# Subtracting x ahead of the fold of y, and joining the two halves of the last product

### What does this kernel compute?

```python
def reference(x, Wff, Wbyp, W_exp):          # x: 32 x 32 x 16 x 16
    v = group_norm(x, 16)
    y = pad(relu(conv3x3(v, Wff)), 1)         # to 32 x 32 x 18 x 18
    flat_x, fy = v.reshape(32, 8192), y.reshape(32, 10368)
    for _ in range(5):
        r = flat_x - fy @ W_exp.T             # W_exp: 8192 x 10368, f32
        e = sqrt(sum(r * r))
        fy = fy + 0.01 * (r / e) @ W_exp
    return x + inner(fy) + conv1x1(v, Wbyp)
```

### Which lines change?

The matmul that subtracts x leaves `product1` and becomes `minus_x`, which is called for the next slab just before `fold_y` of the present one; the first step of a pass calls it for its own slab too. The wait for x's transfer moves with it. The two halves of `product2_last`, which stood after chunks 4 and 6, are now one call after chunk 4. The last step of a pass gets a function of its own, as it has no next slab. All counts of work stay as they were.

```diff
--- before.py
+++ after.py
@@ -513,18 +513,21 @@
                                             x_shift[:, b0:b0 + CONV_IMAGES, H:H + HW], start=True, stop=True)
                 last.then_inc(byp_psum, 1)
 
-            def product1(S, n, b, parity, x_loads=None, s_of=None):
+            def minus_x(b, parity, x_loads=None):
+
+                if b is None:
+                    pe.wait_ge(x_kept_landed, 16)
+                    x = x_kept
+                else:
+                    pe.wait_ge(x_landed[b], x_loads * 16)
+                    x = x_rows[:, b]
+                rows = xs_of(b) * Q
+                nc.tensor.matmul(y_bank[parity][0:B, 0:rows], minus_fold[:, :], x[:, 0:rows], start=True, stop=False)
+
+            def product1(S, n, b, parity, s_of=None):
 
                 rows = xs_of(b) * Q
                 y, turned = y_bank[parity][:, 0:rows], wT[:, SLOT_AT[slot_of(n, parity)]:]
-                if n == 0:
-                    if b is None:
-                        pe.wait_ge(x_kept_landed, 16)
-                        x = x_kept
-                    else:
-                        pe.wait_ge(x_landed[b], x_loads * 16)
-                        x = x_rows[:, b]
-                    nc.tensor.matmul(y[0:B], minus_fold[:, :], x[:, 0:rows], start=True, stop=False)
                 pe.wait_ge(t_ready, S * CHUNKS + (n + 1))
                 for block in range(CHUNK_AT[n], CHUNK_AT[n + 1]):
                     k, i = block % QUADS, block - CHUNK_AT[n]
@@ -577,23 +580,32 @@
                 if x == xs - 1:
                     last.then_inc(last_done, 1)
 
-            def step(S, b, parity, before, x_loads=None, first=False):
+            def step(S, b, parity, before, after, x_loads=None, first=False):
 
                 xs = xs_of(before)
                 for n in range(CHUNKS):
-                    product1(S, n, b, parity, x_loads, s_of=S - 1 if n == 0 else None)
+                    product1(S, n, b, parity, s_of=S - 1 if n == 0 else None)
                     if n < 2:
                         product2(before, range(n * xs // 2, (n + 1) * xs // 2), first)
                     elif n == 4:
-                        product2_last(before, range(xs // 2), first)
-                    elif n == 6:
-                        product2_last(before, range(xs // 2, xs), first)
+                        product2_last(before, range(xs), first)
+                minus_x(after, 1 - parity, x_loads)
                 fold_y(S, b, parity)
 
+            def last_step(S):
+                for n in range(CHUNKS):
+                    product1(S, n, 1, 0, s_of=S - 1 if n == 0 else None)
+                    if n < 2:
+                        product2(0, range(n * XS // 2, (n + 1) * XS // 2), False)
+                    elif n == 4:
+                        product2_last(0, range(XS), False)
+
             def first_step(p):
+                minus_x(0, 0, loads_before(p, 0))
                 for n in range(CHUNKS):
                     pe.wait_ge(f_ready, p * 6 + (PIECE_OF[n] + 1))
-                    product1(p * STEPS, n, 0, 0, loads_before(p, 0))
+                    product1(p * STEPS, n, 0, 0)
+                minus_x(1, 1, loads_before(p, 0))
                 fold_y(p * STEPS, 0, 0)
 
             def pass_end(p):
@@ -631,13 +643,14 @@
                 for _ in range(2 * FILL[p]):
                     pe.wait_ge(consts, 1)
                 first_step(p)
-                step(S + 1, 1, 1, 0, loads_before(p, 0), first=True)
-                step(S + 2, None, 0, 1)
-                step(S + 3, 0, 1, None, loads_before(p, 1))
+                step(S + 1, 1, 1, 0, None, first=True)
+                step(S + 2, None, 0, 1, 0, loads_before(p, 1))
+                step(S + 3, 0, 1, None, 1, loads_before(p, 1))
                 with pe.Fori(1, SLABS // 2 - 1) as i:
                     for j in range(2):
-                        step(i * 2 + (S + 2 + j), 1 - j, j, j, i + (loads_before(p, 0) + j))
-                step(S + SLABS, 1, 0, 0, loads_before(p, LOADS))
+                        step(i * 2 + (S + 2 + j), 1 - j, j, j, j, i + (loads_before(p, 1)))
+                last_step(S + SLABS)
+                fold_y(S + SLABS, 1, 0)
                 pass_end(p)
```

### What did one profiled run look like?

The page is one execution under the profiler, slowest core; times in us unless marked ns, Lnnn a source line. Parts: engine busy times, 40 slices in busy tenths (PEclk is TensorE's granted clock), DMA queues, the critical chain, the costliest instruction groups (busy, mean ns, idle before and its releaser), DMA issues.

```text
span 4296.9 us, 188933 instructions
## 1 busy us (share of the span) xinstructions
PE 4048.4 (94%) x87698; PEld 2292.4 (53%) x87698; DVE 3796.0 (88%) x2473; ACT 207.7 (5%) x656; POOL 6.6 (0%) x14
## 2 busy tenths in 40 slices
PE   3999999989999999799999998999999989999998
PEld 1555555555555555455555554555555545555554
DVE  4899999989999999699999998999999879999997
ACT  0000000000000000000000000000000000000000
POOL 0000000000000000000000000000000000000000
PEclk9999999999999999899999999999999999999999
DMA  8999999958999999389999994999999759999997
GB/s 286 375 419 417 419 418 417 419 206 351 419 418 418 419 417 419 146 351 418 419 417 419 418 400 163 414 418 419 418 418 419 310 206 411 419 418 417 419 417 289
DMA packets 193627, 1632.90 MB, mean 380 GB/s; under 512 B 23552, under 2 KB 36192, under 8 KB 89184
## 3 DMA queue, kind: packets, MB, share of 16 engines
q1 hardware_dynamic: 176304, 1616.98, 91.0%
q10 hardware_dynamic: 17200, 13.98, 1.4%
HBM read 1626.40 MB, written 4.47 MB: 380 GB/s over the span
## 4 chain that ended last, share of the span: by engine, by line
PE 92%; DVE 3%; issue 3%; ACT 2%; DMA 0%; POOL 0%; ACTq 0%; POOLq 0%; DVEq 0%
PE bank L534 36%; PE bank L559 33%; PE bank L573 15%; PE bank L546 5%; DVE wT L403 2%; PE bank L527 2%; ACT y_sb L332 2%; DVE fT L460 0%; DVE wT L449 0%; PE bank L505 0%; DMA slab<-f_scratch 0%; PE bank L611 0%; ACTq L318 0%; DVE sT L423 0%; DVE fT L417 0%
## 5 line engine op out<-in xcount | busy, mean ns | idle before, releaser
L403 DVE STREAM_TRANSPOSE wT<-slab 128x1536 f32<-128x1536 f32 (+2 forms) x2150 | 3629.7, 1748 | 186.6 <-PE bank L534 184.6
L534 PE MATMUL bank<-wT,fT 128*32 128x192 f32 (+1 forms) x34830 | 1776.3, 330 | 31.9 <-DVE fT L460 21.4
L534 PEld LDWEIGHTS bank<-wT,fT 128*32 128x32 f32 x34830 | 1128.5, 110 | 822.3 <-DVE wT L403 278.7
L559 PE MATMUL bank<-slab,sT 32*32 32x512 f32 x40960 | 1464.4, 598 | 13.9 <-issue 10.5
L559 PEld LDWEIGHTS bank<-slab,sT 32*32 32x32 f32 x40960 | 600.9, 103 | 620.3 <-issue 507.7
L573 PE MATMUL bank<-slab,sT 64*64 64x256 f32 (+1 forms) x10240 | 715.0, 398 | 0.0
L573 PEld LDWEIGHTS bank<-slab,sT 64*64 64x64 f32 x10240 | 416.7, 132 | 210.9 <-issue 131.7
L423 DVE STREAM_TRANSPOSE sT<-bank 128x384 f32<-128x384 f32 (+1 forms) x215 | 124.6, 580 | 217.9 <-PE bank L546 217.3
L546 PE MATMUL bank<-y_sb,fold_to 128*128 128x192 f32 (+1 forms) x860 | 197.0, 352 | 90.3 <-ACT y_sb L332 90.3
L332 ACT ACTIVATE y_sb<-bank 128x192 f32<-128x192 f32 (+1 forms) x215 | 71.0, 330 | 3608.5 <-PE bank L534 3608.5
L546 PEld LDWEIGHTS bank<-y_sb,fold_to 128*128 128x128 f32 x860 | 133.8, 189 | 170.8 <-ACT y_sb L332 170.8
(11 more groups left out here) (48 smaller groups left out, 58.7 us busy)
## 6 DMA issues: line engine op xcount, KB each, us to landing
slab<-w_pieces SPq DMA_DIRECT2D x808, 1536.0 KB, 12.7
slab<-w_left SPq DMA_DIRECT2D x202, 864.0 KB, 13.2
slab<-w_right SPq DMA_DIRECT2D x202, 768.0 KB, 14.5
x_rows<-xn_scratch ACTq DMA_DIRECT2D x202, 24.0 KB, 5.3
slab<-kept_pieces SPq DMA_DIRECT2D x4, 1024.0 KB, 25.6
slab<-xn_scratch ACTq DMA_DIRECT2D x3, 1024.0 KB, 12.7
f_scratch<-slab ACTq DMA_DIRECT2D x16, 81.0 KB, 1.9
slab<-f_scratch ACTq DMA_DIRECT2D x4, 324.0 KB, 5.4
```

The costliest lines, as they stand in the source:

```text
L403: nc.vector.transpose(to, of).then_inc(t_ready, 1)
L534: done = nc.tensor.matmul(y[k * B:(k + 1) * B], fT[:, block * B:(block + 1) * B], turned[:, i * rows:(i + 1) * rows], start=(0 < block < Q ...
L559: last = nc.tensor.matmul(g_bank[q][n * B:(n + 1) * B, :], sT[rows, at:at + B], piece_of(b, n)[rows, x * BANK:(x + 1) * BANK], start=first ...
```

### How fast was the old version?

| | |
|---|---|
| median of 3 runs | 4299.79 us (4296.21 to 4300.3) |
| profiled execution | 4298.73 us, span 4296.9 us |
| TensorE matmul busy | 4048.4 us, 94% |
| VectorE busy | 3796.0 us, 88% |
| DMA | 1632.90 MB, mean 380 GB/s over the span |
| one steady step, fold start to fold start | 1557.33 to 1576.43 us, 19.10 us |
| wait of the load queue for `product2` | 2563.2 us in 200 waits |
| VectorE's waits for main pieces | 1.8 us in 5 waits |

### What happened to the run time?

Run time went down by 1.1%.

The changed kernel takes 4251.01 us (4248.93 to 4252.47) against 4299.0 us for the kernel before in the same series: a ratio of 0.9889, with an interval of 0.9872 to 0.9906.

What follows compares the result with a forecast made beforehand. The prediction took the transfers to bound a step at some 19.0 us. First four steps (2 us), last step (0.5 us) and lag (about 1 us) gave 3.5 us per pass, 17 us in five: 4283 us, range 4260 to 4300.

Steps and rivals of the forecast that it cites:

- the move of x: Chunk 0 of product1: x's matmul costs about 0.33 us; ahead of the fold nearly all of it is saved.
- two changes of shape: TensorE, last product joined: about 0.2 us per switch of shape, partly overlapped; two go, some 0.3 us saved per step.
- the pace of the transfers: Repeated step: the transfers set a floor of some 19.0 us, hardly below what the step takes now.
- the first steps: First four steps of a pass, before loads run without a break: 4 x 0.5 = 2 us saved.
- the last one: Last step of a pass: 0.5 us saved.
- 1 us of lag: Each pass: about 1 us by which TensorE was behind the transfers, counted as saved.
- 0.5 us of TensorE time per step: TensorE in each step: about 0.5 us saved in all, which over 215 steps would be 107 us.
- the transfers cap the gain: About 38 consecutive loads per pass can't go faster, so most of TensorE's 107 us doesn't reach the end.
- this wait: Last block of chunk 0: waiting for sT may give back 0.1 us of the saving.
- The way to a slower kernel: Repeated step: new instruction order stalls issue or chunk 9, 0.1 us in 200 steps, 4320 us; chance of slower 0.08.

### Why was the prediction wrong?

**The main cause of the gain is the join of the last product's two halves.** With the join alone the kernel took 4252.5 us, with the whole change 4251.0, with the move of x alone 4297.1, and before 4299. In a repeated step the way from chunk 2 to the copy of y went from 9.23 to 8.95 us: 48 matmuls in a row took 3.06 us instead of 2 x 1.60, and chunks 5 to 9 in a row saved the other 0.14. The forecast of some 0.3 us for two changes of shape that go was right. The Trainium skill says on its page "TensorEngine Tiling (Array Packing)", in Key Properties, that changing the tiling mode drains TensorE; the chunks and the last product use different shapes (128x32 and 64x64), and the 0.28 us for two changes fewer agree that a change costs time, some 0.14 us; the draining itself shows in no row.

**The step that failed: the pace of the transfers.** The forecast was that a step can't fall below some 19.0 us, hardly below the 19.10 it took, so that only the first steps, the last one and 1 us of lag would count: 3.5 us per pass. The repeated steps were thus put at next to nothing. Measured, 9.5 us came off each pass on average, 7.6 of them in its 36 repeated steps, which went from 19.10 to 18.89 us on average; the transfers' pace is 18.90 us at 422 to 423 GB/s. A row of the kernel before already said so: at 422 GB/s, the rate early in a pass, the 7.99 MB of a step take 18.93 us, 0.17 less than 19.10, which over some 38 steps is 6.5 us per pass. With that term the sum is 10.0 us per pass and some 4249 us; that this is so near the measured time is in part luck, as most of the other terms rest on 0.5 us of TensorE time per step, where 0.28 were gained. The term was rounded away, because the DMA engines' share of 1.01 in the steady step was taken for the limit itself. It wasn't: with 5.6% fewer bytes to load, the kernel before took the same time (4300.9 against 4299.0 us), so TensorE's chain had set the 19.10 us, and the 418 GB/s were its demand. The Trainium skill's page "Perfetto Trace Analysis", section Roofline, gives about 435 GB/s as the aggregate of a core's 16 DMA engines; no run here went beyond 423 in any fortieth of its span, and no run shows what sets the rate at 422 to 423.

**That the transfers cap the gain was right in kind.** With five sixths of the last product cut out of most steps, TensorE was only 88% busy, the late steps still took 18.90 us on average, and the whole 4242.6. But the cap takes little: the engines' own pace after the change is 18.82 us, and when the changed kernel had 5.6% less to load, its time fell only to 4246.4 us. Some waits for transfers were left in that run, so it is not the whole of the cap. The 180 repeated steps of the changed kernel take 13 us more than 18.82 each, and that much is the estimate of what the cap costs there: about a quarter of the 0.28 us per step that TensorE gave, not five sixths of it.

**The move of x was forecast at some 0.33 us of a step and is worth nothing.** With it alone the ratio was 0.9993 (0.9984 to 1.0003). The matmul does fit into the gap before the fold, as forecast. What was missed is that the second product doesn't wait for chunk 0's length but for sT, which it takes from the fold: fold, transpose of the fold by VectorE (0.58 us), last block of chunk 0. From the fold to the second product it is 2.04 us with x in chunk 0 and 2.03 without, and the time that x left turned up as a wait of 0.27 us for sT. The forecast allowed 0.1 us for this wait; it was 0.27, and nothing was left to save. So TensorE gained 0.28 us per step and not 0.5. Two errors thus partly hid each other: its gain was taken too large, and the share of it that reaches the end far too small.

**The way to a slower kernel didn't come about.** The forecast's strongest rival was that the new order of instructions makes every step stall a little, for issue or for chunk 9 from VectorE, 4320 us. The waits of the chunks' weight loads for issue fell, from 274.8 to 240.5 us in all, and a late chunk 9 would have shown before the copy of y, where the time only fell. The danger was real for another chunk, though: with the join placed after chunk 6 instead of chunk 4, TensorE comes to chunk 6 before VectorE has turned it, each step takes 18.98 us, and half of the gain is lost (4274.7 us).

### What carries over to other kernels?

A DMA share of 1.0 didn't mean here that the engines were at their highest rate (1.01 at 419 GB/s and at 423): compute the step from the highest rate that a long stretch shows, multiply even a small difference by the number of steps, and test who sets the pace by loading less. Before work is taken off an engine, ask what the next thing behind it waits for; if that is a chain through other engines, as sT here, the work was free. Joining two runs of one matmul shape paid for each change of shape that went, but only where the run that follows had its data: the place of the join was worth half of the gain.

### What did the runs show of the hardware?

The rate of the transfers had a ceiling that repeats within a few tenths of a per cent: 421 to 423 GB/s in the slices inside the passes of the changed kernel, and 422 to 423 in the one with most of the last product left out. The DMA engines' busy share hardly tells rates apart: it is 0.97 at 396 GB/s (the kernel before with 5.6% less to load), and 1.01 both at 419 (before) and at 423 (after). And with about 2.6 us of matmuls removed from a step, its pace ahead of the transfers' limit fell only from 18.82 to 18.74 us: VectorE may turn chunk 6 only when TensorE has used chunk 2, and its transposes of the last chunks, 1.8 us each, then made TensorE wait up to 1.00 us. That chain lay right below TensorE's own.
